# Row maxima of two whole attentions from three of nine part products, two heads side by side

**Profile.** How to read it: one execution, slowest core, us unless ns; L and a number is a source line. 1 busy time by engine, 2 the same in 40 slices (tenths; PEclk the granted TensorE clock), 3 DMA queues, 4 the chain that set the end, 5 groups by cost and what they waited for, 6 DMA issues and landing times. The chain is left out here.

```text
span 1235.1 us, 15385 instructions; the slowest of 8 cores (1220.0 to 1235.1 us)
## 1 busy us (share of the span) xinstructions
PE 999.4 (81%) x5026; PEld 488.6 (40%) x5026; DVE 775.4 (63%) x2048; ACT 488.0 (40%) x713; POOL 330.1 (27%) x216
## 2 busy tenths in 40 slices
PE   2988887676668779878858999799994899977868
PEld 1323323223426443444522333467662234343336
DVE  3779879896677462625658895432135888626725
ACT  2663232231310433443321667543433265741343
POOL 0279897884000631520171000100014000021000
PEclk9767779998658989988966999999997799997878
DMA  3357686762400000001163110000006111001000
GB/s 83 111 171 204 159 201 169 216 169 74 169 1 12 26 1 0 1 1 49 52 193 80 48 30 2 9 1 1 1 2 221 45 42 31 2 2 52 2 1 5
DMA packets 26543, 81.46 MB, mean 66 GB/s; under 512 B 5705, under 2 KB 11337, under 8 KB 25625
## 3 DMA queue, kind: packets, MB, share of 16 engines
q1 hardware_dynamic: 25937, 80.15, 23.1%
q10 hardware_dynamic: 528, 0.34, 0.1%
HBM read 74.58 MB, written 3.93 MB: 64 GB/s over the span
## 5 line engine op out<-in xcount | busy, mean ns | idle before, releaser
L680 DVE TENSOR_TENSOR_SCAN scratch<-psum,scratch 128x1024 f32<-128x1024 f32 x62 | 140.6, 2281 | 7.8 <-POOL scratch L604 7.2
L559 ACT ACTIVATE psum<-weights,small 128x1024 f32<-128x1024 f32 x62 | 69.4, 1121 | 144.9 <-DVE scratch L680 144.9
L1437 ACT ACTIVATE scratch<-psum 128x1024 f32<-128x1024 f32 (+1 forms) x96 | 88.2, 954 | 92.9 <-PE psum L1394 62.8
L2347 DVE SCALAR_TENSOR_TENSOR x_stream<-psum,expert_weights,x_stream 128x128 f32<-128x128 f32 x192 | 54.1, 344 | 99.5 <-PE psum L2259 88.1
L2259 PEld LDWEIGHTS psum<-weights,scratch 128*128 128x128 f32 x832 | 102.8, 197 | 20.3 <-issue 14.2
L433 PE MATMUL psum<-products,constants 128*128 128x512 f32 x176 | 102.0, 721 | 8.4 <-DVE products L688 8.4
L2259 PE MATMUL psum<-weights,scratch 128*128 128x128 f32 x832 | 106.8, 283 | 1.3 <-DVE expert_weights L2180 0.5
L1373 PE MATMUL psum<-weights 125*128 125x512 bf16 (+3 forms) x192 | 64.0, 387 | 34.4 <-DMA weights<-q_parts 29.6
L2304 ACT ACTIVATE scratch<-psum,weights 128x512 f32<-128x512 f32 x80 | 55.2, 690 | 89.4 <-PE psum L2244 89.4
L1463 DVE TENSOR_REDUCE small<-psum 128x1 f32<-128x512 f32 x128 | 84.7, 685 | 8.8 <-PE psum L1373 7.2
L2244 PE MATMUL psum<-scratch,weights 128*128 128x512 f32 (+1 forms) x192 | 77.6, 553 | 3.9 <-ACTq L2290 2.2
(11 more groups left out here) (386 smaller groups left out, 1829.0 us busy)
## 6 DMA issues: line engine op xcount, KB each, us to landing
normed<-bc_rows SPq DMA_DIRECT2D x43, 512.0 KB, 5.4
normed_again<-bc_rows SPq DMA_DIRECT2D x31, 512.0 KB, 6.1
normed_t<-bc_rows SPq DMA_DIRECT2D x10, 512.0 KB, 8.1
weights<-in_retention SPq DMA_DIRECT2D x1, 5066.5 KB, 17.4
weights<-in_wide_experts SPq DMA_DIRECT2D x1, 4193.0 KB, 16.9
weights<-in_gated_layer SPq DMA_DIRECT2D x1, 3868.5 KB, 14.3
weights<-k_parts SPq DMA_DIRECT2D x24, 96.0 KB
weights<-q_parts SPq DMA_DIRECT2D x24, 96.0 KB
```

What stands on the lines that cost most here:

```text
L559: nc.scalar.activation(decay(m), delta[b][:, k, :], ACT.Exp, scale=neg_a[:, k, n:n + 1]).then_inc(s_dec, 1)
L680: nc.vector.tensor_tensor_scan(state[:, m % DEPTH, :], decay(m), inp[:, m % DEPTH, :], 0.0, ALU.mult, ALU.add).then_inc(s_st, 1)
L1437: nc.scalar.activation(room_of(n, t)[:, 2 * pair:2 * pair + 2, 0:w], c.psum[:, first:first + 2, 0:w], ACT.Exp, scale=SCORE_SCALE).then_inc ...
L2347: ins = nc.vector.scalar_tensor_tensor(out=d, in0=bank[:, t * P:(t + 1) * P], scalar=c.cw_flat[:, bass.ds(g * TG * NE + t * NE + e, 1)], i ...
```

**Timings so far.**

- time, median of 3 runs: 1244.93 us (1243.87 to 1303.67)
- profiled execution: 1236.82 us, span 1235.1 us on its slowest core (the eight: 1220.0 to 1235.1 us)
- TensorE, VectorE, ScalarE busy over the span: 81%, 63%, 40%
- page attention, exponentials (L1437): 658.7 us to about 783 us
- causal attention, first maxima to last exponential: from about 950 us to 1093 us
- maxima, both attentions: L1463 / L1469 busy on VectorE: 84.7 us / 56.6 us and 67.1 us
- idle of TensorE before row units (L1373) for maxima: L1469 / L1463: 64.0 us / 27.7 us

**Reference program.**

```python
scores = q @ k.T / sqrt(8)                # one head: 1024 x 1024, 8 numbers in each dot product
scores = where(allowed, scores, -inf)     # page: k//32 <= q//32; causal: k <= q
out    = softmax(scores, axis=-1) @ v
```

**Modification.** The row units read operands of their own (the "sides"): for two heads each, a strip of 64 partitions with 24 product rows (high x high, high x middle, middle x high), under them 32 rows of the page mask in the page attention. A pair of heads is two matmuls, one on each strip, into two neighbouring banks, and one maximum over both banks. The maximum of keys below 512 and that above are joined once a step. The causal mask of the rows is now added by two more matmuls of 128 columns on each pair on the diagonal; the masked maximum with its mask on VectorE is gone. The key units are single heads in a ring of three banks, each with an exponential of its own; they still use all nine products. The rows' ring is two pairs of banks. Each half of a group's side is 8 more DMAs, issued ahead of the 6 of the full operands; in the page attention the page rows of a side are 8 more, once for each of two sides. The order of the steps changes at the end, and the numbers of the model that lays the order down.

```diff
-RING_BANKS = (4, 5, 6)
-STEPS = [(g, half) for g in range(NGROUPS - 1) for half in (0, 1)] + [(NGROUPS - 1, 1), (NGROUPS - 1, 0)]
+RING_BANKS = (3, 5)
+KEY_BANKS = (0, 1, 2)
+SIDES, STRIPS, STRIP_ROWS, ROW_PRODUCTS = 2, 2, 64, 24
+STEPS = [(0, 0), (0, 1), (1, 0), (1, 1), (2, 1), (3, 1), (3, 0), (2, 0)]
...
+def load_side_half(eng, g, half, dram_q, dram_k, side, sem):
...
+    for strip in range(STRIPS):
+        at, of = STRIP_ROWS * strip, first + strip * span
+        both, one = slice(at, at + 2 * HD_), slice(at + 2 * HD_, at + 3 * HD_)
+        for dst, dram, rows, stride, part in ((k_side, dram_k, both, HEADS * GRP, 0), (q_side, dram_q, both, 0, 0),
+                                              (k_side, dram_k, one, None, 0), (q_side, dram_q, one, None, 1)):
...
+            eng.dma_start(dst[rows, cols], src).then_inc(sem, 16)
...
         if n == 2:
             sp.wait_ge(c.half_stored[0], c.half_stores[0])
+            ops.load_side(sp, 0, 0)
             ops.load(sp, 0, 0)
...
             c.clear(sp)
             ops.second_half(sp)          # loads side (0, 1), then operands (0, 1)
+            ops.load_side_pages(sp, 1)
+            ops.load_side(sp, 1, 0)
             sp.wait_ge(s_zero, 1)
             ops.load(sp, 1, 0)
             for n, (g, half) in enumerate(STEPS):
...
                 if n == 0:
+                    ops.load_side(sp, 1, 1)
                     ops.load(sp, 1, 1)
                     sp.wait_ge(s_zero, BUFS - 1)
                     ops.constant_rows(sp)
+                if n % 2 == 1 and n // 2 + SIDES < NGROUPS:
+                    for side in (0, 1):
+                        ops.load_side(sp, n // 2 + SIDES, side)
                 if n == 1:
                     for side in (0, 1):
                         ops.load(sp, 2, side)
...
-                nc.tensor.matmul(c.bank(bank)[:, 0:hi - lo], q_buf[g % BUFS][0:MAX_ROW, at:at + P],
-                                 k_buf[g % BUFS][0:MAX_ROW, keys:keys + hi - lo], start=True, stop=True).then_inc(s_rs, 1)
+                for strip in range(STRIPS):
+                    rows = slice(STRIP_ROWS * strip, STRIP_ROWS * strip + ROW_PRODUCTS + (0 if causal else PAGES))
+                    ins = nc.tensor.matmul(c.bank(bank + strip)[:, 0:w], queries_side[rows, at:at + P], keys_side[rows, keys:keys + w], start=True, stop=True)
+                if causal and lo + w == (i + 1) * P:
+                    for strip in range(STRIPS):
+                        ins = nc.tensor.matmul(c.bank(bank + strip)[:, w - P:w], c.ident_bf, c.causal_bf, start=False, stop=True, skip_group_check=True)
+                ins.then_inc(s_rs, 1)
...
-                first = KEY_BANK + 2 * (unit % 2)
-                nc.scalar.activation(room_of(n, t)[:, 2 * pair:2 * pair + 2, 0:w], c.psum[:, first:first + 2, 0:w], ACT.Exp,
+                nc.scalar.activation(room_of(n, t)[:, h, 0:w], c.bank(KEY_BANKS[unit % len(KEY_BANKS)])[:, 0:w], ACT.Exp,
                                      scale=SCORE_SCALE).then_inc(s_exp, 1)
...
-                if i >= HALF_TILES and lo == 0:
-                    nc.vector.tensor_reduce(low, scores, AX.X, ALU.max, negate=True).then_inc(s_max, 1)
-                else:
...
-                    nc.vector.tensor_tensor_reduce(junk[:, row_number(n, u) % 2, 0:w], scores, wide_mask[:, GRP - w:GRP], -1.0,
-                                                   low if lo else 3.0e38, ALU.add, ALU.min, dst).then_inc(s_max, 1)
+                to = low_max[n % 2] if i >= HALF_TILES and lo == 0 else neg_max[n % 2]
+                nc.vector.tensor_reduce(by_head(to)[:, :, x, i % HALF_TILES], c.psum[:, bank:bank + STRIPS, 0:pair_width(i, lo)], AX.X, ALU.max,
+                                        negate=True).then_inc(s_max, 1)
+
+            def join(n):
+                if STEPS[n][1]:
+                    dve.wait_ge(s_max, ROWS_BEFORE[n + 1])
+                    nc.vector.tensor_tensor(neg_max[n % 2], low_max[n % 2], neg_max[n % 2], ALU.min).then_inc(s_join, 1)
```

More of the change, by code:

```diff
@@ L907, with row_pairs, pair_width, diagonal @@
 PAGE, PAGES = 32, SEQ // 32
-RING_BANKS = (4, 5, 6)
-STEPS = [(g, half) for g in range(NGROUPS - 1) for half in (0, 1)] + [(NGROUPS - 1, 1), (NGROUPS - 1, 0)]
[L910 to L917, removed]
+RING_BANKS = (3, 5)
+KEY_BANKS = (0, 1, 2)
+SIDES, STRIPS, STRIP_ROWS, ROW_PRODUCTS = 2, 2, 64, 24
+STRIP_HEADS = 4 // STRIPS
+SIDE_LOADS = 16 * 4 * STRIPS
+STEPS = [(0, 0), (0, 1), (1, 0), (1, 1), (2, 1), (3, 1), (3, 0), (2, 0)]
+TURN_AFTER = 3
+def row_pairs(half):
+    return [(i, x, lo) for i in reversed(range(half * HALF_TILES, (half + 1) * HALF_TILES)) for x in range(STRIP_HEADS) for lo in range(0, (half + 1) * GRP, GRP)]
+def pair_width(i, lo):
+    return min(GRP, (i + 1) * P - lo)
 def key_tiles(half):
     return [(j, GRP - max(0, j * P - half * GRP)) for j in range((half + 1) * HALF_TILES)]
-ROW_UNITS = [row_units(half) for half in range(2)]
+ROW_PAIRS = [row_pairs(half) for half in range(2)]
 KEY_TILES = [key_tiles(half) for half in range(2)]
-ROWS_BEFORE = [sum(len(ROW_UNITS[half]) for _, half in STEPS[:n]) for n in range(len(STEPS) + 1)]
+ROWS_BEFORE = [sum(len(ROW_PAIRS[half]) for _, half in STEPS[:n]) for n in range(len(STEPS) + 1)]
 TILES_BEFORE = [sum(len(KEY_TILES[half]) for _, half in STEPS[:n]) for n in range(len(STEPS) + 1)]
-MASKED_BEFORE = [HALF_TILES * n for n in range(len(STEPS) + 1)]
-def attention_order():
+HALVES_BEFORE = [sum(half for _, half in STEPS[:n]) for n in range(len(STEPS) + 1)]
+def diagonal(n, t):
+    return t // HALF_TILES == STEPS[n][1]
+def attention_order(causal):
     row_items = []
     for n, (_, half) in enumerate(STEPS):
-        units = [("row", n, u) for u in range(len(ROW_UNITS[half]))]
+        units = [("row", n, u) for u in range(len(ROW_PAIRS[half]))]
         for k in range(LINKS):
             if n:
-                units.insert(2 * k, ("link", n - 1, k))
+                units.insert(k + k // 2, ("link", n - 1, k))
         if n:
@@ L945, in attention_order @@
     row_items += [("link", len(STEPS) - 1, k) for k in range(LINKS)] + [("turn", len(STEPS) - 1, 0)]
-    key_items = [("key", n, (t, pair)) for n, (_, half) in enumerate(STEPS) for t in range(len(KEY_TILES[half])) for pair in range(2)]
+    key_items = [("key", n, (t, h)) for n, (_, half) in enumerate(STEPS) for t in range(len(KEY_TILES[half])) for h in range(HG)]
     out, values, ends = [], [], []
-    ring, exp_done, rows_set, keys_done, copied = [0.0] * len(RING_BANKS), [0.0, 0.0], {}, {}, {-1: 0.0}
+    ring, exp_done, rows_set, keys_done, copied = [0.0] * len(RING_BANKS), [0.0] * len(KEY_BANKS), {}, {}, {-1: 0.0}
     added, split_done = 0, 0.0
@@ L986, in attention_order @@
             else:
[L987 to L990, removed]
+                i, _, lo = ROW_PAIRS[STEPS[n][1]][u]
+                w = pair_width(i, lo)
+                pe += w * 0.42 + 20 + MASK_TIME * (causal and lo + w == (i + 1) * P)
+                dve = max(dve, pe + DELAY) + STRIPS * w * 1.05 + 70
             ring.append(dve)
         elif what == "key":
-            _, n, (t, pair) = key_items.pop(0)
-            out.append(("key", n, (t, pair)))
+            _, n, (t, h) = key_items.pop(0)
+            out.append(("key", n, (t, h)))
             w = KEY_TILES[STEPS[n][1]][t][1]
-            pe += 2 * (w * 0.42 + 40)
-            act = max(act, pe + DELAY) + 2 * w * 0.83 + 180
+            pe += w * 0.42 + 10 + MASK_TIME // 2 * (causal and diagonal(n, t))
+            act = max(act, pe + DELAY) + w * 0.83 + 180
             exp_done.append(act)
-            if pair == 1:
+            if h == HG - 1:
                 values.append((n, t, act))
@@ L1026 @@
 ENOUGH = 1400
-LINKS = 4
+LINKS = 5
+MASK_TIME = 120
 SCORE_SCALE = 1.0 / float(np.sqrt(8.0))
@@ L1052, in load_half @@
         eng.dma_start(q_buf[i * rows:(i + 1) * rows, cols], src).then_inc(sem, 16)
+def load_side_half(eng, g, half, dram_q, dram_k, side, sem):
+    q_side, k_side = side
+    span, first = STRIP_HEADS * GRP, half * HD_ * PARTS * HEADS * GRP + g * HG * GRP
+    cols = slice(half * span, (half + 1) * span)
+    for strip in range(STRIPS):
[3 more added lines that the diff above has]
+                                              (k_side, dram_k, one, None, 0), (q_side, dram_q, one, None, 1)):
+            repeat = [] if stride is None else [[stride, 2]]
+            src = bass.AP(dram.tensor, of + part * HEADS * GRP, [[PARTS * HEADS * GRP, HD_]] + repeat + [[1, span]])
+            eng.dma_start(dst[rows, cols], src).then_inc(sem, 16)
 def store_parts(c, sp, parts, ops, heads, ready, pages_set):
@@ L1221, in __init__ @@
         self.base = list(c.loads)
+        self.side_base, self.side_once = list(c.side_loads), 0 if pages is None else 16 * 2 * STRIPS
+        for n in range(SIDES):
+            for half in range(2):
+                c.side_loads[2 * n + half] += self.side_once + SIDE_LOADS * len(range(n, NGROUPS, SIDES))
         for n in range(BUFS):
```

(65 more changed lines are left out.)

52 lines of the change are left out of this document (24 added, 28 removed).

**Outcome.** New time over old: 1.0281, so slower.

The kernel became slower. After the change it took 1280.41 us (median of 4 runs, 1270.61 to 1286.26), before it 1253.04 us (median of 4, with the one run more on the same chip); the ratio is 1.0281, 95% interval 1.0158 to 1.0405. That it is slower is clear, whether by more than 2% is not. The ratio isn't that of the two medians, as it leaves out executions in which a die ran longer at a lower granted clock (1303.67 us of the kernel before is one).

The account below looks back on a forecast made before the run. The prediction took TensorE's summed work as the bound, VectorE close behind. Gains of 0 to 5 us in the page attention and 8 to 12 in the causal one, about 12 together, gave 1233 us, between 1212 and 1256.

Parts of the forecast that it names:

- the sum of TensorE's work sets the end: Both attentions: TensorE is busy 16.97 of 17 us, VectorE 16.43; side-by-side strips remove about 15 us of row matmuls an attention.
- the 7 to 14 us counted: VectorE's maxima, each attention: 96 double maxima instead of 192 single ones take 7 to 14 us off VectorE.
- The first keys come 15 to 20 us later in the page attention, 10 to 15 in the causal one: SyncE's queue: 24 more side loads and 8 of page rows stand ahead of the first maxima; about 15 us can't be hidden.
- This takes the gain of the page attention, and the causal one keeps 8 to 12 us: Late exponentials pile up behind ScalarE; 0 to 5 us gained in the page attention, 8 to 12 us in the causal one.
- 96 more exponentials an attention cost 10 to 16 us of ScalarE, bearable where it waits: ScalarE, each attention: 96 more exponentials at about 0.1 to 0.17 us fixed cost each, 10 to 16 us.
- The mask matmuls of 8 to 12 us in the causal attention: TensorE, causal attention: 128 added mask matmuls cost 8 to 12 us and eat most of TensorE's gain there.
- The way to slower: Both attentions: late keys keep TensorE at half clock longer and exponentials become the limit, at 1258 us; slower had chance 0.14.

**Why the prediction was wrong.**

The prediction was 1233 us, 1% faster, between 1212 and 1256 us. It came out 2.8% slower. Below, the key phase of an attention is the time from its first key matmul to its last exponential, and a tile is four heads' keys of one block of 128, with up to 512 queries.

The main cause is the queue of SyncE. It issues its DMAs one after another at 0.3 to 0.8 us each, and the change put the loads of the operands that only the row units read ahead of the three small DMAs with the first step's maxima. In the page attention (core 3) the maxima were ready at 643.74 us and issued at 655.71 us, and TensorE, which takes its instructions in order, stood still for 12.77 us; in the causal attention it was 7.24 us. Before the change they went out 0.03 us after they were ready, and TensorE waited 0.54 and 0.53 us. The kernel before with these loads alone added took 1260.31 us against 1231.81 us, a ratio of 1.0222 (1.0194 to 1.0250) of the measured 1.0281. The Trainium skill says in "DMA: Bandwidth & Descriptors", section "Anatomy of one DMA — SWDGE (gpsimd) path", that DMA engines don't wait for semaphores and such a wait happens on the issuing sequencer before dispatch. The trace of the kernel before agrees: SyncE issued nothing from 637.59 us until 641.35 us, when the first maxima were ready. The second cause is the key units by single heads in three banks, which alone took 1248.11 us against 1231.81 us, a ratio of 1.0097 (1.0062 to 1.0131).

Step by step:

- *TensorE and VectorE are both nearly full, so the sum of TensorE's work sets the end, and it falls by 15 us an attention, less 8 to 12 us for masks.* The fall failed. From the first rows to the last exponential (median of the cores) TensorE was busy for 129.5 us before and 123.3 us after in the page attention, and for 135.5 and 140.6 us in the causal one: 1.1 us less in both together, where the terms give 18 to 22 us. The row matmuls alone did fall, by 24.4 us of their own busy time in the page attention, where they partly overlap others. What ate it is a term that was put at nothing: key units by single heads, which were counted on ScalarE only. Alone they raised TensorE's busy time by 4.8 and 3.1 us. The masks, about 11 us, took the rest. VectorE's maxima fell by 16.4 us in the page attention (104.8 to 88.4 us), more than the 7 to 14 us counted. That TensorE's sum sets the end isn't refuted. In the causal attention it grew by 7.0 us in the key phase (123.0 to 130.0 us), and the phase by 7.9 us. With the rows cut to 128 keys in the kernel with the reordered queue, TensorE lost 24.8 us of work and both attentions 21.1 of 367.5 us. VectorE isn't close behind: there it lost 92.6 us, for the same 21.1 us. In the page attention the sum doesn't hold, as the key phase grew from 122.9 to 128.1 us with TensorE's work in it at 117.0 and 116.5 us. There ScalarE works and waits by turns with TensorE: it takes three exponentials in 1.58 us and waits 0.77 to 0.93 us, while TensorE runs values for 1.06 us, then a row pair, and only then the next keys. This timeline (core 3, TensorE and ScalarE) shows one such turn of 2.34 us and the start of the next; over four tiles of 512 with one copy by ScalarE among them it was 2.90 us for a tile's four heads (711.56 to 723.15 us):

```profile
717.22 0.39 PE L1439 MATMUL psum<-weights 56*128 56x512 bf16 x2
717.54 0.39 PE L1465 MATMUL psum<-scratch 128*128 128x512 bf16 x1
...
717.97 1.57 ACT L1505 ACTIVATE products<-psum 128x512 f32<-128x512 f32 x3 [0.93 <-PE psum L1465]
...
718.57 1.06 PE L1479 MATMUL psum<-scratch 128*32 128x512 f32 x8
...
719.56 0.39 PE L1439 MATMUL psum<-weights 56*128 56x512 bf16 x2
...
719.88 0.39 PE L1465 MATMUL psum<-scratch 128*128 128x512 bf16 x1
...
720.31 1.58 ACT L1505 ACTIVATE normed_t<-psum 128x512 f32<-128x512 f32 x3 [0.77 <-PE psum L1465]
```

- *The first keys come 15 to 20 us later in the page attention, 10 to 15 in the causal one.* Right in size: measured from the weights' issue they came 4.9 + 12.0 = 16.9 us and 3.8 + 7.0 = 10.8 us later.
- *This takes the gain of the page attention, and the causal one keeps 8 to 12 us.* Failed. The late start went to the end one for one. With the loads alone added, both attentions grew by 29.2 us, of which 27.5 us lay before the first key; the stretch after it made up for none of it. The sum was not sound before any run: 15 us less 8 to 12 us of masks are 3 to 7 us of TensorE in the causal attention, which can't pay for keys that come 10 to 15 us later and leave 8 to 12 us. Its route was taken too narrowly as well: not only the exponentials start late, the row units and VectorE are held back too, since TensorE meets the waiting key unit first.
- *96 more exponentials an attention cost 10 to 16 us of ScalarE, bearable where it waits.* The size was a little high: the exponentials of core 3's page attention grew by 8.5 us, from 74.9 to 83.5. "Bearable" failed: with single-head keys alone the key phases grew by 8.2 and 5.6 us. Whether it is the further exponentials, the three banks in place of four (TensorE waits 0.26 us a tile for one to come free) or TensorE's own 4.8 and 3.1 us that lengthen them isn't parted.
- *The mask matmuls of 8 to 12 us in the causal attention.* Not tried alone, but the size agrees with the traces: TensorE's busy time is 17.3 us higher in the causal than in the page attention after the change and 6.0 us before it, so about 11 us are theirs, an estimate by difference.
- *The way to slower was TensorE at half clock for longer and exponentials as the limit, at 1258 us.* The late keys came, but not these two. With the loads alone the key phases kept their lengths within 1.1 us and core 3's granted clock in them was 0.95 and 0.94 (0.95 before, 0.93 after the change; it is the wait ahead of the first key that passes at 0.50). And ScalarE is busy for 84.6 of the 128.1 us.

Added up, the loads alone (29.2 us) and the single heads alone (15.3 us) are 44.5 us in both attentions, and the change has 40.1 us. So what the halved row matmuls, the double maxima, the mask matmuls and the new order of steps do together is about 4 us of gain by this sum, which takes the parts as adding up; none of them was tried alone. The Trainium skill says in "TensorEngine Tiling (Array Packing)", section "PSUM Bottleneck", that tiling speeds up TensorE but not the emptying of PSUM. The trace agrees in part: a pair of row matmuls takes 0.39 us and the maximum that empties its banks 1.22 us; but VectorE's 92.6 us less with narrow rows bought 21.1 us at most, so the emptying isn't what kept the gain away here.

What stays open: how much the new operands would be worth if their loads left SyncE's queue altogether. With the queue reordered a wait of 8.0 us came back elsewhere, and with the loads of the first group's sides alone the first row matmuls were still late by 5.1 and 3.5 us. Issuing them from another engine's queue wasn't tried.

**What to carry to other kernels.**

Count the DMA instructions of a queue as well as its bytes: at 0.3 to 0.7 us each, 18 small loads ahead of one small DMA that an in-order engine waits for held back all engines for about 12 us here. Before counting less work of one kind as gain, add up the engine's busy time with all that the change adds to it: here the halved rows left TensorE with 1.1 us less in two attentions. And count an instruction that is split in two on every engine that it touches, and the banks that it leaves: an engine that was busy for 76 of 123 us of the stage did not hide it.

**What the runs showed of the hardware.**

- Two matmuls on strips of 64 partitions (24 or 56 rows used in each) run side by side: a pair of 512 columns takes 0.39 us at full clock, as long as one of them, and 0.61 us at a granted clock of 0.50.
- One maximum over two banks of 512 elements takes 1222 ns, of one bank 685 or 686 ns: 149 ns saved for two.
- Exponentials from PSUM follow one another closer than their durations say: three of 512 elements, 0.6 us each, end 1.57 us after the first began, two of 1024 after 1.94 us.
- The granted clock differed between cores in one and the same stage: 0.81 on one core and 0.98 on another, which needed 156.5 and 133.2 us for it.
- Leaving out two thirds of a short matmul's columns doesn't leave out two thirds of its time: the row matmuls of core 3's page attention went from 35.7 to 22.6 us of TensorE's busy time.
